# An embedding, retention and expert tower: first group added and measured tile by tile on VectorE, one wait shortened, products of constants placed anew, tables loaded ahead

### What does this kernel compute?

```python
h = emb_table[x] + positional_encoding            # x (4, 1024), rows of 256
a = layernorm(h)
xn = ln(a, norm1_w, norm1_b)
q, k, v, gate = xn@wq+bq, xn@wk+bk, xn@wv+bv, silu(xn@wg+bg)   # 16 heads of 16
ret = (q @ k.T * hd**-0.5 * Dmat) @ v             # Dmat: causal decay of each head
a = a + (gate * groupnorm(ret)) @ wo + bo
u, g = split(ln(a, norm2_w, norm2_b) @ w_in + b_in)            # hidden 682
a = a + (silu(u) * g) @ w_out + b_out
h = h + a
t = layernorm(h)
w, e = top_k(softmax(t @ gate_w + gate_b), 2)     # normalized; at most 308 tokens for an expert
return h + sum of w * (gelu(t @ w1[e] + b1[e]) @ w2[e] + b2[e])
```

### What does the change do?

The first group's positions are added by VectorE, tile by tile as each gather lands, with the tile's statistics behind each add; before, GpSimd added all four tiles at once. The weights are requested when the second gather has landed, the query weights count on a semaphore of their own, and the preparation of the others stands behind the first group's normalization and transposition on ScalarE and VectorE. Dummy activations load ScalarE's tables of Silu at the start and of Gelu before the experts. In the first step two constant products stand before the wait for the first mask and one before the last transposition; three more stand before the experts, and one in the first expert. The output product of the feed-forward layer waits for five of the six evictions of its step, as it writes the bank that the fifth frees.

```diff
--- before.py
+++ after.py
@@ -118,6 +118,7 @@
         ones = sb("ones", [P, P], bf16)
         half = sb("half", [P, 64])
         two_ones = sb("two_ones", [P, 1])
+        table = sb("table", [P, 2])
         euler = sb("euler", [P, J])
 
         q_tab = const[:, K_Q:K_K].rearrange("p (m n) -> p m n", m=KD)
@@ -224,6 +225,8 @@
         strict_set = sem("strict_set")
         passed = sem("passed")
         slots_empty = sem("slots_empty")
+        emb_first = [sem(f"emb_first{j}") for j in range(J)]
+        pos_added, in_wq = sem("pos_added"), sem("in_wq")
         first_idx_in, idx_in, emb_landed = sem("first_idx_in"), sem("idx_in"), sem("emb_landed")
 
         h_set, stats_h, ve_h_set, va_h_set, r1_set, r2_set, a_set, an_set, abo_set = (
@@ -327,10 +330,10 @@
             sp.dma_start(row[:, :, :], rows[0:2, :].partition_broadcast(P)).then_inc(in_small, 16)
             sp.dma_start(gb[:, :], gate_b.partition_broadcast(P)).then_inc(in_small, 16)
             sp.dma_start(Gw[:, :, :], gate_w.rearrange("(k p) n -> p k n", p=P)).then_inc(in_small, 16)
-            sp.wait_ge(emb_landed, 16 * J)
+            sp.wait_ge(emb_first[1], 16)
             for dst, src in ((Wq, wq), (Wk, wk), (Wg, wg), (Wv, wv), (Wo, wo)):
-                sp.dma_start(dst[:, :, :], src.rearrange("(k p) n -> p k n", p=P)).then_inc(in_w, 16)
-            sp.wait_ge(h_set, 1)
+                sp.dma_start(dst[:, :, :], src.rearrange("(k p) n -> p k n", p=P)).then_inc(in_wq if dst is Wq else in_w, 16)
+            sp.wait_ge(pos_added, J)
             sp.dma_start(pe_tab[:, :, :], positions[1]).then_inc(pe_in, 16)
             sp.dma_start(Win[:, :, :], w_in.rearrange("(k p) n -> p k n", p=P)).then_inc(in_ffn, 16)
             full = HID // P
@@ -345,7 +348,7 @@
             sp.dma_start(B1[:, :, :], b1).then_inc(in_moe, 16)
             sp.dma_start(B2[:, :, :], b2).then_inc(in_moe, 16)
 
-            sp.wait_ge(emb_landed, 16 * 2 * J)
+            sp.wait_ge(emb_landed, 16 * J)
             sp.wait_ge(in_empty, 16)
 
             sp.dma_start(xe.rearrange("(e p j) n -> p e (j n)", e=E, p=SP_),
@@ -367,7 +370,7 @@
                     wait(sp, hf_set, 2 * s)
                     sp.dma_start(out_g[s - 1], hf[:, :, :]).then_inc(out_done, 16)
                 if not isinstance(s, int) or s + 2 < G:
-                    wait(sp, h_set, s + 2)
+                    wait(sp, h_set, s + 1)
                     sp.dma_start(pe_tab[:, :, :], positions[par]).then_inc(pe_in, 16)
             steps(sp, step)
 
@@ -401,12 +404,19 @@
                     wait_apart(pool, idx_in, 16 * g)
                 for j in range(J):
                     pool.indirect_dma_start(hres[par][:, j, :], None, emb,
-                                            bass.IndirectOffsetOnAxis(ap=idxg[:, j:j + 1], axis=0)).then_inc(emb_landed, 16)
+                                            bass.IndirectOffsetOnAxis(ap=idxg[:, j:j + 1], axis=0)).then_inc(
+                                                emb_landed if g else emb_first[j], 16)
 
             def head(g, par):
-                wait_apart(pool, emb_landed, 16 * J * (g + 1))
+                if g == 0:
+                    for j in range(J):
+                        pool.wait_ge(emb_first[j], 16)
+                else:
+                    wait_apart(pool, emb_landed, 16 * J * g)
                 if not isinstance(g, int) or g < G - 1:
                     pool.dma_start(idxg[:, :], idx[g + 1]).then_inc(idx_in, 16)
+                if g == 0:
+                    return
                 wait_apart(pool, pe_in, 16 * (g + 1))
                 pool.tensor_tensor(hres[par][:, :, :], hres[par][:, :, :], pe_tab[:, :, :],
                                    ALU.add).then_inc(h_set, 1)
@@ -563,13 +573,16 @@
                                               scale=vcol(V_N1W + k), bias=vcol(V_N1B + k))
                     last.then_inc(xT_taken, 1)
 
-            act.wait_ge(in_w, 16 * 5)
-            for high, raw in ((Wqh, Wq), (Wkh, Wk), (Wgh, Wg), (Wvh, Wv)):
+            act.activation(table[:, 0:1], const[:, 0:1], ACT.Silu)
+            normed(0, 0)
+            act.wait_ge(in_wq, 16)
+            act.activation(Wqh[:, :, :], Wq[:, :, :], ACT.Copy).then_inc(w_high, 1)
+            xT(0)
+            act.wait_ge(in_w, 16 * 4)
+            for high, raw in ((Wkh, Wk), (Wgh, Wg), (Wvh, Wv)):
                 if raw is Wv:
-                    normed(0, 0)
                     act.wait_ge(v_centred, 1)
                 act.activation(high[:, :, :], raw[:, :, :], ACT.Copy).then_inc(w_high, 1)
-            xT(0)
             act.wait_ge(in_ffn, 96)
             for k in range(KD):
                 act.activation(Winh[:, k, :], Win[:, k, :], ACT.Copy).then_inc(winout_high, 1)
@@ -715,6 +728,7 @@
                                               bias=mr_2[:, j:j + 1])
                     last.then_inc(x2n_set, 1)
             steps(act, step)
+            act.activation(table[:, 1:2], const[:, 0:1], ACT.Gelu)
 
             act.wait_ge(in_moe, 32)
 
@@ -798,7 +812,7 @@
                 return n + ahead + which
 
             def head_stats(g, par, n_bn):
-                wait(dve, h_set, g + 1)
+                wait(dve, h_set, g)
                 stats(hres[par], st_h, mv_h, stats_h, n_bn)
 
             def head_norm(g, par):
@@ -810,20 +824,24 @@
                                              ALU.subtract, ALU.mult)
                 last.then_inc(a_set, 1)
 
-            head_stats(0, 0, 1)
+            dve.wait_ge(pe_in, 16)
+            for j in range(J):
+                dve.wait_ge(emb_first[j], 16)
+                dve.tensor_tensor(hres[0][:, j, :], hres[0][:, j, :], pe_tab[:, j, :], ALU.add).then_inc(pos_added, 1)
+                dve.wait_ge(pos_added, j + 1)
+                last = dve.bn_stats(st_h[:, j, :], hres[0][:, j, :])
+            last.then_inc(bn, 1)
+            dve.wait_ge(bn, 1)
+            for j in range(J):
+                last = dve.bn_aggr(mv_h[:, j, :], st_h[:, j, :])
+            last.then_inc(stats_h, 1)
             head_norm(0, 0)
 
-            dve.wait_ge(in_w, 16 * 5)
-            for n, (v, rows_) in enumerate(((Wv[:, :, :].rearrange("p k (h d) -> p (k h) d", d=HD), KD * H),
-                                            (row[:, 0, :].rearrange("p (h d) -> p h d", d=HD), H))):
-                mean = vmean[:, 32 * n:32 * n + rows_]
-                dve.tensor_reduce(mean, v, AX.X, ALU.add).then_inc(vmean_set, 1)
-                dve.wait_ge(vmean_set, n + 1)
-                dve.scalar_tensor_tensor(v, mean.unsqueeze(2).to_broadcast([P, rows_, HD]), -1.0 / HD, v,
-                                         ALU.mult, ALU.add).then_inc(v_centred, 1)
-            for n, (low, raw, high) in enumerate(((Wql, Wq, Wqh), (Wkl, Wk, Wkh), (Wgl, Wg, Wgh), (Wvl, Wv, Wvh))):
+            def low_part(n, low, raw, high):
                 dve.wait_ge(w_high, n + 1)
                 dve.tensor_tensor(low[:, :, :], raw[:, :, :], high[:, :, :].bitcast(f32), ALU.subtract).then_inc(w_low, 1)
+
+            low_part(0, Wql, Wq, Wqh)
 
             def xn_low(g):
                 for k in range(KD):
@@ -841,8 +859,19 @@
                     ALU.add, ALU.mult).then_inc(qk_taken, 1)
 
             xn_low(0)
+            dve.wait_ge(in_w, 16 * 4)
+            for n, (v, rows_) in enumerate(((Wv[:, :, :].rearrange("p k (h d) -> p (k h) d", d=HD), KD * H),
+                                            (row[:, 0, :].rearrange("p (h d) -> p h d", d=HD), H))):
+                mean = vmean[:, 32 * n:32 * n + rows_]
+                dve.tensor_reduce(mean, v, AX.X, ALU.add).then_inc(vmean_set, 1)
+                dve.wait_ge(vmean_set, n + 1)
+                dve.scalar_tensor_tensor(v, mean.unsqueeze(2).to_broadcast([P, rows_, HD]), -1.0 / HD, v,
+                                         ALU.mult, ALU.add).then_inc(v_centred, 1)
+            low_part(1, Wkl, Wk, Wkh)
+            low_part(2, Wgl, Wg, Wgh)
             take_qk(0, 0)
             take_qk(0, 1)
+            low_part(3, Wvl, Wv, Wvh)
             for n, (low, raw, high) in enumerate([(Winl[:, k, :], Win[:, k, :], Winh[:, k, :]) for k in range(KD)] + [
                     (Woutl[:, 0:NH - 1, :], Wout[:, 0:NH - 1, :], Wouth[:, 0:NH - 1, :]),
                     (Woutl[:, NH - 1, :], Wout[:, NH - 1, :], Wouth[:, NH - 1, :])]):
@@ -1195,7 +1224,6 @@
                     pe.matmul(bank[b][:, :], ident, const[:, 0:GT], start=True, stop=True)
 
             xT(0)
-            pe.wait_ge(in_w, 16 * 5)
 
             def split_product(o, k, left, right):
 
@@ -1324,6 +1352,9 @@
                     if c > 0:
                         last = kv(c)
                     last.then_inc(kv_full, 1)
+                    if not second and c == 0:
+                        wait(pe, gate_taken, KD)
+                        keep_busy(5, 2)
                     wait(pe, sc_masked, 16 * s + 4 * c + 4)
                     for n in range(4):
                         m, o = n // 2, n % 2
```

(15 more changed lines are left out.)

### What did one profiled run look like?

One profiled execution on the slowest core, in us unless ns is written; L12 is line 12 of the kernel. 1 busy time (PEld: TensorE's weight loads), 2 busy tenths in 40 slices (PEclk: granted clock), 3 DMA queues, 4 the chain that ended last, 5 costly groups with the idle time before them and its releaser, 6 DMA issues.

```text
span 1058.4 us, 24201 instructions
## 1 busy us (share of the span) xinstructions
PE 983.1 (93%) x8854; PEld 879.4 (83%) x8854; DVE 814.5 (77%) x1813; ACT 565.8 (53%) x1023; POOL 582.5 (55%) x439
## 2 busy tenths in 40 slices
PE   1889999999999999998887999999999999999993
PEld 0757887878788888876737999999999999999993
DVE  4666878788787978776527888888888888888981
ACT  3435554545545455543215666666666666666661
POOL 6163567565757667544232366555655557555654
PEclk9899999999999999999997999999999999999997
DMA  8763020111111010003013665666556765566532
GB/s 259 189 162 96 2 81 23 56 46 41 61 41 51 23 54 9 31 7 103 30 50 117 195 190 168 168 200 202 169 180 173 207 190 169 167 198 204 170 96 33
DMA packets 52060, 122.04 MB, mean 115 GB/s; under 512 B 9796, under 2 KB 36222, under 8 KB 43795
## 3 DMA queue, kind: packets, MB, share of 16 engines
q1 hardware_dynamic: 32307, 101.22, 29.8%
q0 software_dynamic: 19680, 19.82, 9.7%
HBM read 90.60 MB, written 33.36 MB: 117 GB/s over the span
## 4 chain that ended last, share of the span: by engine, by line
PE 73%; DVE 8%; POOL 8%; issue 6%; DMA 2%; ACT 2%; POOLq 0%; SPq 0%; ACTq 0%
PE bank L1181 66%; POOL xe L457 3%; DVE sm L904 2%; PE bank L1502 2%; POOL out L523 1%; PE bank L1493 1%; DMA out<-yw,meta 1%; PE bank L1195 1%; POOL hres L411 1%; DVE prodl L896 1%; POOL hf L469 1%; POOL hres L403 1%; DVE small L787 1%; POOL small L480 1%; PE bank L1470 1%
## 5 line engine op out<-in xcount | busy, mean ns | idle before, releaser
L755 ACT ACTIVATE he<-bank,B 128x308 f32<-128x308 f32 x256 | 132.8, 519 | 171.2 <-PE bank L1181 165.5
L509 POOL TENSOR_TENSOR W2l<-W,W2h 128x1024 fp32r<-128x1024 f32 x32 | 100.9, 3152 | 183.8 <-ACT W2h L736 183.8
L1159 DVE CAST heh<-he 128x308 fp32r<-128x308 f32 x256 | 139.8, 546 | 57.6 <-ACT he L755 57.4
L523 POOL DMA_INDIRECT out<-yw,meta x96 | 158.5, 1651 | 34.7 <-issue 30.0
L1181 PE MATMUL bank<-xeh,W1h 128*128 128x308 f32 x512 | 163.9, 320 | 7.1 <-issue 5.9
L1181 PE MATMUL bank<-xel,W1h 128*128 128x308 f32 x512 | 157.4, 307 | 0.0
L1181 PE MATMUL bank<-heh,W2h 128*128 128x308 f32 x512 | 156.7, 306 | 0.7 <-DVE yT L1146 0.7
L1181 PE MATMUL bank<-xeh,W1l 128*128 128x308 f32 x512 | 156.7, 306 | 0.0
L1181 PE MATMUL bank<-hel,W2h 128*128 128x308 f32 x512 | 155.9, 304 | 0.0
L1181 PE MATMUL bank<-heh,W2l 128*128 128x308 f32 x512 | 155.5, 304 | 0.0
L1161 DVE TENSOR_TENSOR hel<-he,heh 128x308 fp32r<-128x308 f32 x256 | 122.8, 480 | 8.8
(11 more groups left out here) (213 smaller groups left out, 2369.3 us busy)
## 6 DMA issues: line engine op xcount, KB each, us to landing
W<-w SPq DMA_DIRECT2D x64, 1024.0 KB, 5.9
xe<-pl SPq DMA_DIRECT2D x1, 10062.0 KB
xr<-xe SPq DMA_DIRECT2D x32, 314.4 KB
pe_tab<-positions SPq DMA_DIRECT2D x8, 512.0 KB, 4.6
out<-hf SPq DMA_DIRECT2D x8, 512.0 KB, 3.2
out<-yw,meta POOLq DMA_INDIRECT x96, 6.7
Win<-w_in SPq DMA_DIRECT2D x1, 1364.0 KB
xe<-pl,slot POOLq DMA_INDIRECT x64
```

Source lines behind the costliest of these rows:

```text
L509: pool.tensor_tensor(W2l[b][:, t, :], W2[:, t, :], W2h[b][:, t, :].bitcast(f32), ALU.subtract).then_inc(w2l_also, 1)
L523: pool.indirect_dma_start(out, bass.IndirectOffsetOnAxis(ap=meta[b][0:SR[j], j, 0:1].bitcast(i32), axis=0), yw[b][0:SR[j], j, :], None, co ...
L755: act.activation(he[:, m % 2, :], bank[m % 4][:, 0:C], ACT.Gelu, bias=B1_col(e, m)).then_inc(h1_taken, 1)
L1159: dve.tensor_copy(heh[b][:, m, :], he[:, m % 2, :]).then_inc(heh_set, 1)
```

### What were the times without the change?

| | us |
|---|---|
| median of 3 runs | 1060.34 (1058.43 to 1060.76) |
| the profiled execution, its own time | 1060.22 |
| its span | 1058.4 |
| TensorE busy in it | 983.1 (93%) |
| VectorE, ScalarE, GpSimd busy | 814.5, 565.8, 582.5 |
| TensorE's mean granted clock | 0.981 of full |

### What did the forecast say?

The experts' steady work was taken as untouched, the gain coming from four places of the chain into it: 3.2 + 1.5 + 2.5 + 1.5 = 8.7 us, giving 1051.6 us. Predicted 1051.8 us, range 1048 to 1056.

### Faster or slower?

| | before | after |
|---|---|---|
| median, us | 1060.34 | 1054.48 (1053.23 to 1056.07) |
| span of the profiled execution, us | 1058.4 | 1053.4 |
| its own time, us | 1060.22 | 1055.21 |
| TensorE's mean granted clock | 0.981 | 0.988 |

The account below looks back on a forecast made before the run.

Parts of the forecast that it names:

- The shorter wait of the output product: Eight feed-forward steps: output product no longer waits for the sixth eviction; about 0.35 us a steady step, 2.5 us with the last.
- The start: Chain before the first step: earlier statistics gain 2.7 us, normalization no longer behind weight copies another 0.6; term 3.2 us.
- The first link: At the start, adds and statistics tile by tile behind the gathers: statistics end near 11.9 us, 2.7 earlier.
- the other weights are prepared under the query products: At the start, weights other than the query weights are prepared while TensorE runs query products; part of the 3.2 us term.
- The first step's clock: First step: two constant products fit the mask wait and may hold the clock for 64 small products; 1.5 of 1.74 us.
- The experts' start: Before the experts: three more constant products fill TensorE's 2.8 us wait for first rows, one the next; 1.5 us counted.
- The strongest case against: Earlier weight transfers slow the last two gathers by 3 us, constants overrun waits, GpSimd's sequence takes back step gains; 1061 us.

### Why the prediction came near in the total and failed at the start

The prediction was 1051.8 us with a range of 1048 to 1056; measured were 1054.48. The direction and three of its four mechanisms held, but of the 8.7 us that it summed up 5.9 came: the largest term, for the start, brought nothing that the time shows, and the range was wide enough to hold the miss.

**The main cause of the gain** is the shorter wait of the feed-forward layer's output product (five evictions instead of six) together with the constant products that TensorE multiplies in its waits. With the wait for the sixth eviction put back alone the kernel took 0.9968 of the time before instead of 0.9947, which makes the wait worth 2.2 us; with the constant products as before it took 0.9963, which makes them worth 1.7 us net (2.2 us by medians on one chip). The new start adds nothing that the time shows: with the old start and all the rest the ratio was 0.9944; there the first mask came 1.14 us later than in the changed kernel, but the router's rows of the last step only 0.21 us later. These shares add up to about 4 us of the 5.9; each is uncertain by over 1 us, and the difference stays open.

**The shorter wait of the output product, predicted 2.5 us, was right.** It had been argued that a middle step gains only about 0.35 us, since the next transposition waits for normalized rows. The traces show 0.25 us a step (five steps went from 293.87 to 292.62 us), the transposition at 124.00 right behind the rows that end at 123.94, and a larger gain, 1.34 us, over the last two steps, which transpose no next group and so have no such cap.

**The start, predicted 3.2 us, is the term that failed most.** The first link held: statistics ended 2.4 us earlier, the normalization began 2.9 and the first query product 2.9 us earlier. The step that failed is "the other weights are prepared under the query products", which took their preparation to cost nothing there. It overlooked two things, and only 1.3 us of the 2.9 reached the first mask.

First, VectorE's preparation moved beside GpSimd's additions. The centring of the value weights took 2.38 us (0.69 before), and their low part 2.23 (0.68 before). Each ended about 0.55 us after the GpSimd addition beside it: 22.74 + 2.38 = 25.12, and 23.29 + 2.38 = 25.67; 28.21 + 2.43 = 30.64, and 28.97 + 2.23 = 31.20. So VectorE seems to have stood still and then run. With the additions held back by one wait they took 0.69 and 0.68 us, the keys were taken at 34.10 and not at 35.84, the first mask began 0.76 us earlier, and the kernel took 1052.59 us, ratio 0.9921. In the kernel before, GpSimd's addition at 28.58 ran beside a VectorE instruction too, the taking of the queries at 28.66, but that one reads one operand from a bank, and it took its usual 0.75 us:

```profile
18.52 0.69 DVE L822 SCALAR_TENSOR_TENSOR Wv<-small,Wv 128x512 f32<-128x512 f32 x1
...
21.75 0.68 DVE L826 TENSOR_TENSOR Wvl<-Wv,Wvh 128x512 fp32r<-128x512 f32 x1
...
28.58 2.41 POOL L411 TENSOR_TENSOR hres<-hres,pe_tab 128x1024 f32<-128x1024 f32 x1
...
28.66 0.75 DVE L836 SCALAR_TENSOR_TENSOR qT<-bank,vec,const 128x512 f32<-128x512 f32 x1 [3.08 <-PE bank L1181]
```

The Trainium skill states this difference on the page "SBUF — State Buffer", section "Who interferes with whom": a VectorE instruction with two inputs in SBUF contends with a GpSimd instruction that reads SBUF, while one with at most one such input, outside the 2-port modes, does not. The trace agrees, with 2.38 against 0.69 us and 0.75 us unchanged.

Second, TensorE began earlier but ran slowly for longer. In the kernel before, the first 512-column products stood 0.43 us apart (1.2 GHz) from 25.72 to about 29.3 us; in the changed kernel from 22.80 to about 28.8, and 0.235 apart only then. With GpSimd's additions held back, and so VectorE out of the way, the 60 products up to the transposition took 14.21 us, against 13.17 before: 1.0 us of the earlier start is lost there.

**The first step's clock, predicted 1.5 us, was right in place and given back behind it.** Two constant products ahead of the first mask were to hold the clock for the 64 products behind it. From the first to the last mask the step gained 1.9 us (the 64 products went from 3.96 to 2.22 us). But TensorE then came earlier to the wait for the last scaled rows, which GpSimd's roots of 2.9 us each set. That wait grew from 1.41 to 2.40 us, and the six query products behind it ran at the lower clock, 2.91 us instead of 1.66. With two more constant products in that wait, and seven ahead of the second expert, they took 1.65 us and the kernel 1050.52 us, ratio 0.9901.

**The experts' start, predicted 1.5 us, was right in size.** More constant products were to keep the clock up there. The gain rose from 4.19 to 5.71 us between the router's rows and the second expert's first product. From the first expert's first transposition to that product it is 16.17 us instead of 17.83, and 16.15 or 16.16 in the five other profiles with these constant products (17.85 with the constants as before).

Behind that product 0.8 us were lost again, and why stays open. The first expert ran ahead, its last wait grew from 5.73 to 6.59 us because VectorE and GpSimd set its end, and the 66 products behind it took 11.89 us instead of 11.13. But the longer wait alone does not make them slower: behind the same wait they took 11.06 us with the wait for the sixth eviction put back, 11.14 with GpSimd's additions held back, 10.93 (wait 6.58) with the old start, and 12.12 in a second profile of the changed kernel. The changed kernel first, then the one with the sixth eviction awaited:

```profile
566.28 11.89 PE bank L1210 x66
```

```profile
567.87 11.06 PE bank L1210 x66
```

With seven constant products in this wait they took 9.57. The Gelu table moved from 555.44 to 529.06 us; before, its load of 1.28 us had ended at 556.72, 1.34 us ahead of the first eviction that uses it (558.07), so it was off the path, as predicted. Moving it alone was not tried.

**The strongest case against** was that earlier weight transfers slow the gathers and the step sequence takes everything back. Neither happened: GpSimd saw the last gather of the first group 0.3 us later than before (its next request went out at 10.35, before at 10.02), and the steps kept and enlarged the gain (1.60 us at the third step's first key products, 4.19 at the router's rows of the last).

### What carries over to other kernels?

When work is moved to an earlier, idle stretch of VectorE, look at what GpSimd does in that same stretch: here an instruction with two SBUF inputs beside a GpSimd addition took about as long as the rest of that addition and then its own time (2.38 us instead of 0.69). When TensorE is made to arrive earlier at a wait that another engine sets, the wait grows by as much, and the products behind it may fall to the lower clock, as the six queries did (2.91 us instead of 1.66 behind a wait of 2.40 instead of 1.41). Read the spacing of the first products behind each wait that grew, and fill it. A wait of TensorE that is removed gives only what the next wait on its path leaves: here 0.25 us of 0.57.

### What did the runs show of the hardware?

- VectorE's hold-up is written into its own duration, and the profile names no releaser for it: 3.33 us for an instruction that takes 0.68. In that case the row of the VectorE instruction begins 0.41 us ahead of the GpSimd row (26.81 and 27.22), so the recorded starts do not tell which of the two came first.
- The experts hold a like case, with an instruction that reads a single operand: the CAST of a Gelu output that takes 0.32 us took 2.51 beside GpSimd's low part of the second weights (556.99 to 560.21 us, the CAST from 557.87 to 560.38). In the kernel before one took 2.51 us as well.
- How long the products behind a wait stay slow varies: the second expert's first 66 products took 10.93 to 12.12 us behind waits of 6.58 and 6.59 us, in five profiles. In the changed kernel the first 20 of them stood about 0.26 us apart, with the old start the first 12, and the later ones 0.14.
- TensorE's clock by stretch, from windows of the trace (us; busy us of PE, PEld, DVE, ACT and POOL with counts; granted clock, DMA share, GB/s), the changed kernel first, then the one with more constant products in the two waits:

```profile
0.00:27.00 27.00, 6.14 (x18) 4.92 (x19) 13.57 (x31) 8.82 (x15) 14.57 (x24) 1.00 0.81 255
...
53.00:80.00 27.00, 21.99 (x185) 14.48 (x177) 16.62 (x46) 9.64 (x18) 13.89 (x5) 0.94 0.70 160
...
560.00:575.00 15.00, 8.72 (x45) 8.75 (x46) 10.48 (x22) 6.98 (x12) 1.61 (x3) 0.77 0.50 162
```

```profile
53.00:80.00 27.00, 23.39 (x230) 14.51 (x228) 18.09 (x45) 10.46 (x20) 16.26 (x10) 1.00 0.69 158
...
560.00:575.00 15.00, 14.42 (x74) 10.76 (x73) 12.80 (x22) 8.30 (x14) 3.93 (x3) 1.00 0.49 162
```

The clock of 0.94 and 0.77 became 1.00 in both stretches where a wait was filled. In the first stretch the column reads 1.00 although its products of 512 columns stood 0.43 us apart, and so it does over 22.80 to 28.40 us alone; at the same spacing it reads 0.50 from 70.01 to 72.90 us. At the start of this kernel, then, the spacing tells the clock better than the column.
